# Second mixing product in three units of one PSUM bank, banks waited for one by one, rounds in another order

## The edit

- The second mixing product (S4, 4L2, 4L3) becomes three units of one bank each, every one with its own Relu on ScalarE and its own add-and-min on VectorE; the add to the modes stays one operation after the third.
- A unit waits, for each of its banks, for the one engine that read this bank last, by a count; the first mixing product's evictions count one by one. Most units may now wrap around the end of the eight banks, where they skipped to bank 0 before.
- S2 is split in two units (S2M, S2R), with each emptied by ScalarE.
- The order in a round changes in phases A and C: phase A is one round shorter, S4 and TA follow S3 at other distances, S1 and 6A are spread in twos over more rounds, and the join of phase C (J) has a place of its own in the list.
- The two buffers of hidden values change places, so that the channel matrices fwd_c, which lie over one of them, lie over that of the even quads. Their load waits for quad 18's second product; before it waited for quad 19's.

```diff
 PREP_OPERANDS, PREP_STEPS = 10, 18
 PREP_ROUND = 7
-A_ROUNDS, C_ROUNDS = QUADS + 4, QUADS + 3
+A_ROUNDS, C_ROUNDS = QUADS + 3, QUADS + 3
...
 def first_transform_round(p):
-    return 1 if p == 1 else 6 if p == 2 else 11
+    return 5 * p - 5
 
 
 def flip_round(p):
-    return 5 * p + 10
+    return 5 * p + (9 if p < PASSES - 2 else 10)
+
+
+def flip_rate(p):
+    return 2 if p < PASSES - 2 else 4
 
 
 def last_inverse_round(p):
     return 5 * p + 9
 
 
+def flips(r):
+    found = []
+    for p in range(PASSES - 1):
+        v = flip_rate(p) * (r - flip_round(p))
+        if 0 <= v < PASS_PAIRS * FLIP_UNITS:
+            found += [("6A", p, (v + i) // FLIP_UNITS, (v + i) % FLIP_UNITS) for i in range(flip_rate(p))]
+    return found
+
+
 def order():
+
     o = [("S1", 0, v) for v in range(S1_UNITS)]
     for r in range(A_ROUNDS):
         if r < QUADS:
-            o += [("S2", r)]
-        if 0 <= r - 3 < QUADS:
-            o += [("TA", r - 3)]
-        for p in range(PASSES - 1):
-            if 0 <= r - flip_round(p) < PASS_PAIRS:
-                o += [("6A", p, r - flip_round(p), v) for v in range(FLIP_UNITS)]
+            o += [("S2M", r)]
+        o += flips(r)
+        if 0 <= r - 2 < QUADS:
+            o += [("S4", r - 2, j) for j in range(CHUNKS)]
+        if r < QUADS:
+            o += [("S2R", r)]
+        for p in range(1, PASSES):
+            v = 2 * (r - first_transform_round(p))
+            if 0 <= v < S1_UNITS:
+                o += [("S1", p, v), ("S1", p, v + 1)]
+        if 0 <= r - 1 < QUADS:
+            o += [("S3", r - 1)]
         if r == PREP_ROUND:
             o += [("PR",)]
-        if 0 <= r - 1 < QUADS:
-            o += [("S3", r - 1)]
-        for p in range(1, PASSES):
-            if 0 <= r - first_transform_round(p) < 2:
-                o += [("S1", p, S1_UNITS // 2 * (r - first_transform_round(p)) + v) for v in range(S1_UNITS // 2)]
-        if 0 <= r - 4 < QUADS:
-            o += [("5A", r - 4, 0), ("5A", r - 4, 1)]
-        if 0 <= r - 1 < QUADS:
-            o += [("S4", r - 1)]
-        if 0 <= r - QUADS - 2 < 2:
-            o += [("CF", 0, r - QUADS - 2)]
-    o += [("CF", 1, h) for h in range(2)]
+        if 0 <= r - 3 < QUADS:
+            o += [("5A", r - 3, 0), ("5A", r - 3, 1)]
+        if 0 <= r - 2 < QUADS:
+            o += [("TA", r - 2)]
+    o += [("CF", z, h) for z in range(2) for h in range(2)]
     for h in range(2):
         o += [("H1", 0, 2 * h), ("H1", 0, 2 * h + 1), ("H2", 0, h)]
     o += [("6A", PASSES - 1, g, v) for g in range(PASS_PAIRS) for v in range(FLIP_UNITS)]
@@ -168,55 +182,72 @@
             o += [("CF", z + 1, 1)]
         if z >= 2:
             o += [("CI", z - 2, 1)]
+            if z == ITEMS - 2:
+                o += [("J", 0)]
         o += [("H2", z, 1)]
     for r in range(C_ROUNDS):
         if r < QUADS:
             o += [("3L2", r)]
+        if r == 0:
+            o += [("CI", ITEMS - 2, 0), ("CI", ITEMS - 2, 1)]
         if 0 <= r - 1 < QUADS:
             o += [("3L3", r - 1)]
-        if r < 2:
-            o += [("CI", ITEMS - 2 + r, 0), ("CI", ITEMS - 2 + r, 1)]
+        if r == 0:
+            o += [("CI", ITEMS - 1, 0), ("CI", ITEMS - 1, 1)]
         if 0 <= r - 3 < QUADS:
-            o += [("5C", r - 3, 0), ("5C", r - 3, 1)]
+            o += [("5C", r - 3, 0)]
+        if r + 1 < QUADS:
+            o += [("J", r + 1)]
+        if 0 <= r - 3 < QUADS:
+            o += [("5C", r - 3, 1)]
         if r < QUADS:
-            o += [("4L2", r)]
-        if 0 <= r - 1 < QUADS:
-            o += [("4L3", r - 1)]
+            o += [("4L2", r, j) for j in range(CHUNKS)]
+        if 0 <= r - 2 < QUADS:
+            o += [("TC", r - 2)]
         for p in range(PASSES - 1):
             if 0 <= r - last_inverse_round(p) < S1_UNITS // 2:
                 o += [("6C", p, 2 * (r - last_inverse_round(p)) + v) for v in range(2)]
-        if 0 <= r - 2 < QUADS:
-            o += [("TC", r - 2)]
+        if 0 <= r - 1 < QUADS:
+            o += [("4L3", r - 1, j) for j in range(CHUNKS)]
     o += [("6C", PASSES - 1, v) for v in range(S1_UNITS)]
     return o
...
 class Plan:
-    VECTOR = {"PR"}
-    SCALAR = {"S2", "H1"}
-    BANKS = {"S2": 4, "S3": 4, "3L2": 4, "3L3": 4, "S4": 3, "4L2": 3, "4L3": 3, "TA": 3, "TC": 3}
-    BY_BANK = {"S3", "3L2", "3L3"}
+
+    ONE_EACH = (("act", (0,)), ("vec", (1,)))
+    MINIMUM = (("act", ()), ("vec", (0,)))
+    BLOCKS = tuple(("act" if b < ACT_BLOCKS else "vec", (b,)) for b in range(PASS_B))
+    TURN = (("act", (0, 1)), ("vec", (2,)))
+    EMPTIED = {"S1": ONE_EACH, "S2M": (("act", (0, 1)),), "S2R": (("act", (0, 1)),), "S3": BLOCKS, "3L2": BLOCKS,
+               "3L3": BLOCKS, "S4": MINIMUM, "4L2": MINIMUM, "4L3": MINIMUM, "TA": TURN, "TC": TURN, "5A": ONE_EACH,
+               "5C": ONE_EACH, "6A": ONE_EACH, "6C": ONE_EACH, "PR": (("vec", (0, 1)),), "CF": ONE_EACH, "CI": ONE_EACH,
+               "H1": (("act", (0, 1)),), "H2": (("act", ()), ("vec", (0, 1)))}
+    TOGETHER = {"S2M", "S2R", "TA", "TC", "PR", "H1", "H2"}
 
     def __init__(self):
         self.order = order()
-        self.unit = {key: n for n, key in enumerate(self.order)}
-        self.vec, self.act, v, a = {}, {}, 0, 0
-        self.banks, self.before, owner, at = {}, {}, {}, 0
+        self.unit, self.vec, self.act, self.banks, self.before = {}, {}, {}, {}, {}
+        done, at = {"act": 0, "vec": 0}, 0
+        last = [{} for _ in range(ALL_BANKS)]
         for key in self.order:
-            if key[0] not in self.SCALAR:
-                v += 1
-                self.vec[key] = v
-            if key[0] not in self.VECTOR:
-                a += 1
-                self.act[key] = a
-            n = self.BANKS.get(key[0], 2)
-            if at + n > ALL_BANKS and key[0] not in self.BY_BANK:
+            if key[0] == "J":
+                continue
+            self.unit[key] = len(self.unit)
+            copies = self.EMPTIED[key[0]]
+            n = 1 + max(b for _, banks in copies for b in banks)
+            if at + n > ALL_BANKS and key[0] in self.TOGETHER:
                 at = 0
-            self.banks[key] = [(at + i) % ALL_BANKS for i in range(n)]
+            banks = [(at + i) % ALL_BANKS for i in range(n)]
             at = (at + n) % ALL_BANKS
-            self.before[key] = sorted({owner[b] for b in self.banks[key] if b in owner}, key=self.unit.get)
-            for b in self.banks[key]:
-                owner[b] = key
+            self.banks[key] = banks
+            self.before[key] = {e: max(last[b][e] for b in banks if e in last[b])
+                                for e in ("act", "vec") if any(e in last[b] for b in banks)}
+            for engine, emptied in copies:
+                done[engine] += 1
+                (self.act if engine == "act" else self.vec)[key] = done[engine]
+                for b in emptied:
+                    last[banks[b]] = {engine: done[engine]}
...
         def hidden(slot):
-            at = SHRUNK_AT + QUAD_COLS + slot * HIDDEN_COLS
+            at = SHRUNK_AT + QUAD_COLS + (1 - slot) * HIDDEN_COLS
             return RA[0:ROWS, at:at + HIDDEN_COLS].rearrange("p (b n) -> p b n", n=N)
...
             for r in range(A_ROUNDS):
-                if 1 <= r and r + 2 < QUADS:
-                    wait_filled(sp, ("S2", r + 2 - BM_SLOTS))
-                    load_bm(r + 2)
                 if r == 0:
                     for k in range(X_PARTS // 2, X_PARTS):
                         load_x(1, k)
                 for p in range(1, PASSES):
-                    if 0 <= r - first_transform_round(p) < 2:
-                        for k in range(2 * (r - first_transform_round(p)), 2 * (r - first_transform_round(p)) + 2):
-                            store_stage(p, k, 4)
-                            if p + 1 < PASSES:
-                                load_x(p + 1, k)
-                if 0 <= r - 4 < QUADS:
+                    k = r - first_transform_round(p)
+                    if 0 <= k < X_PARTS:
+                        store_stage(p, k, 4)
+                        if p + 1 < PASSES:
+                            load_x(p + 1, k)
+                if 1 <= r and r + 2 < QUADS:
+                    wait_filled(sp, ("S2R", r + 2 - BM_SLOTS))
+                    load_bm(r + 2)
+                if 0 <= r - 3 < QUADS:
...
-                if r == 21:
-                    wait_filled(sp, ("S4", QUADS - 1))
+                if r == QUADS + 1:
+                    wait_filled(sp, ("S4", QUADS - 2, CHUNKS - 1))
                     sp.dma_start(fwd_c, fwd_c_dram).then_inc(fwd_loaded, 16)
...
             def take(key):
-                for before in plan.before[key]:
-                    wait_emptied(pe, before)
-                return [bank_of(key, i) for i in range(PASS_B)] if key[0] in plan.BY_BANK else unit(key)
+                before = plan.before[key]
+                if "vec" in before:
+                    pe.wait_ge(vec_emptied, before["vec"])
+                if "act" in before:
```

(119 more changed lines are left out.)

103 lines of the change are left out of this document (49 added, 54 removed).

## What the kernel has to compute

```python
def _L3_conv_ref(x, w1, b1, w2, b2):
    bias = x
    xf = jnp.fft.rfft2(x.astype(jnp.float32), axes=(1, 2), norm='ortho')
    xf = xf.reshape(B, H, W // 2 + 1, NUM_BLOCKS, BLOCK)      # 8 blocks of 48 channels
    xr, xi = (xf.real, xf.imag)
    o1r = jax.nn.relu(jnp.einsum('bhwni,nio->bhwno', xr, w1[0]) - jnp.einsum('bhwni,nio->bhwno', xi, w1[1]) + b1[0])
    o1i = jax.nn.relu(jnp.einsum('bhwni,nio->bhwno', xi, w1[0]) + jnp.einsum('bhwni,nio->bhwno', xr, w1[1]) + b1[1])
    o2r = jnp.einsum('bhwni,nio->bhwno', o1r, w2[0]) - jnp.einsum('bhwni,nio->bhwno', o1i, w2[1]) + b2[0]
    o2i = jnp.einsum('bhwni,nio->bhwno', o1i, w2[0]) + jnp.einsum('bhwni,nio->bhwno', o1r, w2[1]) + b2[1]
    o = _softshrink(jnp.stack([o2r, o2i], axis=-1), LAMBDA)
    out = jnp.fft.irfft2(jax.lax.complex(o[..., 0], o[..., 1]).reshape(B, H, W // 2 + 1, C), s=(H, W), axes=(1, 2), norm='ortho')
    return out + bias
```

## The kernel as it stood

| | us |
|---|---|
| time, median of 3 runs | 1062.28 (1054.16 to 1070.97) |
| the profiled execution's own time | 1065.55 |
| span of the profile | 1063.6 |
| PE busy | 866.7 (81%) |
| DVE busy | 537.4 (51%) |
| ACT busy | 411.8 (39%) |
| share of PE in the chain that ended last | 61% |
| mean granted TensorE clock | 0.91 |

### One profiled run, no edit

One profiled execution on the slowest core, in us unless ns is written; L12 is line 12 of the kernel. 1 busy time (PEld: TensorE's weight loads), 2 busy tenths in 40 slices (PEclk: granted clock), 3 DMA queues, 4 the chain that ended last, 5 costly groups with the idle time before them and its releaser, 6 DMA issues.

```text
span 1063.6 us, 18218 instructions
## 1 busy us (share of the span) xinstructions
PE 866.7 (81%) x7144; PEld 475.3 (45%) x7144; DVE 537.4 (51%) x776; ACT 411.8 (39%) x637; POOL 114.4 (11%) x195
## 2 busy tenths in 40 slices
PE   2788888899899783799999998888788878788843
PEld 1445545655665562363444443344344334344421
DVE  1144523244234352268677656566656566655631
ACT  1244434244345221144344433354344444434421
POOL 3022213022213210000010001100000000000001
PEclk8799979699799766899999999899899899989986
DMA  8796775468735955489334154225364448446464
GB/s 270 275 306 195 216 250 176 156 170 229 251 84 158 277 167 169 169 205 210 112 89 125 50 161 138 73 75 150 91 215 153 131 125 271 138 140 217 111 208 142
DMA packets 112933, 182.12 MB, mean 171 GB/s; under 512 B 21045, under 2 KB 98537, under 8 KB 111050
## 3 DMA queue, kind: packets, MB, share of 16 engines
q1 hardware_dynamic: 92530, 139.09, 44.3%
q0 software_dynamic: 17312, 39.41, 11.5%
q10 hardware_dynamic: 3008, 2.46, 0.9%
HBM read 101.60 MB, written 77.07 MB: 168 GB/s over the span
## 4 chain that ended last, share of the span: by engine, by line
PE 61%; DMA 11%; DVE 10%; ACT 9%; issue 4%; SPq 3%; ACTq 2%; POOL 1%; DVEq 0%
PE psum L993 12%; PE psum L1003 8%; PE psum L1034 8%; PE psum L1113 6%; PE psum L1089 6%; PE psum L1073 6%; PE psum L1046 5%; PE psum L1100 3%; DMA RG<-rows_along_h 3%; DVE RA L1466 3%; ACT RA L1290 3%; PE psum L977 2%; DVE RX L1466 2%; PE psum L982 2%; ACT RA L1284 2%
## 5 line engine op out<-in xcount | busy, mean ns | idle before, releaser
L1276 ACT ACTIVATE RD<-psum 128x384 f32<-128x384 f32 (+3 forms) x122 | 71.4, 585 | 124.8 <-PE psum L1034 43.1
L1034 PE MATMUL psum<-RD,const 64*128 64x384 f32 (+1 forms) x640 | 104.4, 437 | 6.1 <-DVE RD L1418 2.5
L906 POOL DMA_DIRECT2D spectrum<-RA x120 | 71.4, 601 | 306.0 <-DVE RA L1443 211.0
L1418 DVE COPY RD<-psum 128x384 f32<-128x384 f32 (+2 forms) x162 | 67.9, 443 | 67.7 <-PE psum L1034 55.6
L1284 ACT ACTIVATE RA<-psum,RW 112x448 f32<-112x448 f32 (+1 forms) x120 | 64.7, 611 | 90.0 <-PE psum L993 87.3
L1003 PE MATMUL psum<-RA,RW 112*32 112x448 f32 (+1 forms) x960 | 95.0, 529 | 2.1 <-ACT RA L1284 2.1
L1466 DVE SCALAR_TENSOR_TENSOR RA<-psum,RA 128x1344 f32<-128x1344 f32 (+1 forms) x30 | 44.3, 1477 | 90.8 <-ACT RA L1290 90.8
L1034 PEld LDWEIGHTS psum<-RD,const 64*128 64x128 f32 x640 | 62.3, 193 | 49.3 <-issue 27.7
L1276 ACT ACTIVATE RA<-psum 128x384 f32<-128x384 f32 (+2 forms) x72 | 48.1, 702 | 86.1 <-PE psum L982 61.2
L1073 PE MATMUL psum<-RG,RA 96*128 96x448 f32 (+3 forms) x160 | 64.1, 546 | 21.2 <-DMA RA<-fwd_c 21.2
L1046 PE MATMUL psum<-const,RG 128*96 128x66 f32 x512 | 62.6, 302 | 20.9 <-DMA RG<-rows_along_h 14.5
(11 more groups left out here) (109 smaller groups left out, 1177.8 us busy)
## 6 DMA issues: line engine op xcount, KB each, us to landing
RG<-rows_along_h SPq DMA_DIRECT2D x7, 3072.0 KB, 11.2
RX<-x SPq DMA_DIRECT2D x16, 768.0 KB, 7.8
rows_along_h<-RD SPq DMA_DIRECT2D x84, 144.0 KB, 3.0
rows_along_w<-RX SPq DMA_DIRECT2D x54, 192.0 KB, 4.0
rows_along_h<-RD SPq DMA_DIRECT2D x56, 168.0 KB, 2.9
out<-RA POOLq DMA_DIRECT2D x12, 768.0 KB, 6.7
RX<-spectrum SPq DMA_DIRECT2D x24, 336.0 KB
RX<-rows_along_w SPq DMA_DIRECT2D x12, 576.0 KB, 5.2
```

What stands on the lines that cost most here:

```text
L906: pool.dma_start(dst, by_chunk(modes_a(s))[rows, j]).then_inc(modes_stored[s % A_SLOTS], 16)
L1034: mm = nc.tensor.matmul(dst, matrices[a][rows], d[rows, ms[0]:ms[-1] + 1, a], start=a == 0, stop=a == 1)
L1276: return nc.scalar.activation(dst, src, ACT.Copy)
L1418: return nc.vector.tensor_copy(dst, src)
```

## Forecast, written ahead of the run

TensorE was taken to bound the kernel where the change acts. From 1062 us, 30 (phase C), 3 (channel matrices) and 10 (phase A) came off and 3 (start) was added: 1022 us, between 998 and 1048 us 8 times in 10.

## Measured

The kernel now needs 8.4% less time.

The changed kernel takes 970.35 us (median of 4 runs, 968.71 to 974.25) against 1062.12 us of the kernel before in the same rounds: a ratio of 0.9164, 95% interval 0.9104 to 0.9224. It was forecast at 1022 us, between 998 and 1048 us.

What follows compares the result with a forecast made beforehand.

Steps and rivals of the forecast that it cites:

- Busy time taken as fixed: Whole kernel: the change removes no arithmetic, and the sum counted only idle time and waits of TensorE, with no fall in busy time.
- TensorE idles 42 us in its rounds; I expect 30 us of it to go.: Phase C's rounds: 240 - 197.69 = 42 us idle; cutting the eviction chain into thirds and freeing banks singly removes 30 us.
- I count 10 us off: Phase A: of the other 48 us of idle time, 10 us go; part is image loads the order doesn't bring closer.
- 3 us of the wait for the channel matrices: End of phase A: of the 21.2 us wait for the channel matrices, 3 us were counted off.
- Most of this wait stays: Wait for the channel matrices, 21.2 us: still sent for only after a late 5A unit's stores, at the same distance from CF.
- At the start, 3 us lost.: Start: two S1 units now stand ahead of the second quad's work and may wait for x, costing 3 us.
- The way to the other side: Smaller operations crowd VectorE and ScalarE; phase A waits of about 2 us in 20 rounds leave about 1060 us; no separate chance.

## Afterwards

### Why the prediction was wrong

The direction, the bottleneck and the place of the larger gain were right, and the size was wrong: 1022 us was forecast, a gain of 40 us, and 970.35 us measured, a gain of 92 us. The step that failed most is that TensorE's busy time was taken as fixed: it fell by 41.3 us. The second is the idle time of phase C, which was counted over part of the phase.

In the profiled executions the kernel became 51 us shorter than forecast. Busy time makes 15.1 us of this in phase C and 23.7 us in phase A, the idle time of phase C 21.8 us more than the forecast, phase B 2.6 us, and the 3 us counted as lost at the start don't show in its 55 us. Against it stand 4.1 us less than forecast from the other waits of phase A, 6.6 us from the wait for the channel matrices and 4.4 us at the end.

**The main cause of the outcome** is the second mixing product in units of one bank together with an order made for them. Without the one-bank units, but with all else, the kernel took 1025.4 us; with them, but with both old orders, 1014.1 us; with both 970.4 us. The old chain was a second product of three banks, a Relu and an add-and-min over three banks each (1317 and 1477 ns on average), and only then the next user of the banks. In thirds (about 0.6 us per operation), the first Relu starts 1.1 us after the second product does and 1.4 us before it ends, where the whole one started after its end; the last bank is empty 1.4 instead of 3.1 us behind the product. TensorE's waits for the shrink in phase C, 28.8 us in two lines alone, fell to 0.5 us.

**Busy time taken as fixed.** This is the step that failed most. The sum counted idle time alone, and a fall of the busy time stood in it at nothing. TensorE's busy time fell by 41.3 us with the same products, 15.1 us of it in phase C, where the mean granted clock rose from 0.95 to 0.97, and 23.7 us in phase A, where it rose from 0.88 to 0.93. In the kernel before, a gap of 3.15 us ahead of the transposes, a group of transposes of 1.52 us and another gap of 0.77 us are followed by these stretches (start:end, length, busy time of the five engines; the third figure from the right is the granted clock):

```profile
839.80:844.40 4.60, 4.60 (x25) 2.24 (x29) 0.28 (x2) 0.14 (x1) 0.54 (x1) 0.50 0.73 255
844.40:847.00 2.60, 2.60 (x28) 1.13 (x20) 0.68 (x1) 1.68 (x3) 0.00 (x0) 0.88 0.55 190
```

At 0.50, the lower level of 1.2 GHz, 24 first products took 4.83 us; at 1.00, 2.4 GHz, 24 such products take 2.52 us in the same kernel (at 56.12 us). Of the 15.1 us that phase C lost in busy time, 13.7 us are in the first mixing product (108.2 to 94.5 us), the one that stood behind those gaps. Over the kernels before and after and ten that undo parts of the change, more idle time in phase C mostly goes with more busy time: 307.9 us busy at 68.5 us idle, 300.8 at 49.6, 297.2 at 36.0, 292.8 at 16.7. But it isn't a fixed price. With the order of phase C alone put back, 32.9 us were idle, 13 of the gaps between 1 and 2 us and only two longer, and the busy time was 292.4 us, no more than in the changed kernel with 16.7 us idle, of which 6.6 us are one gap. So some gaps cost a second time in slow products, as the rows above show for one of 3.15 us, and others don't; what divides them wasn't tried.

In phase A the total idle time says nothing of the busy time: 53.3 us idle went with 279.3 us busy (new orders, second product in three banks), and 48.5 us idle with 305.8 us in the kernel before. What goes with it is the clock. Cut in pieces of 2 us, phase A of the kernel before has 84 us with a granted clock below 0.75, that of the changed kernel 48 us, and the one with 279.3 us busy 40 us. Why the new order leaves fewer such pieces stays open. Filling two long waits with added products supports the part of the clock only weakly (2.8 us on the products behind one wait in two runs, 1.1 us in two others; the whole kernel 965.6 against 970.4 us with overlapping ranges).

**Phase C: "TensorE idles 42 us in its rounds; I expect 30 us of it to go."** This step is the second that failed. The stretch of 760 to 1000 us had been taken for phase C's rounds, but they run from 650.8 to 1027.2 us, and TensorE idled 68.5 us in them. Of these 51.8 us went, 76%, against the forecast share of 71%. So the share expected to go was nearly right, and the base that it was applied to was well over a third too small, because the phase was taken to begin 109 us later than it does and to end 27 us earlier. This step is short by 22 us, about 19 us of it through the base.

**Phase A: "I count 10 us off" of the other waits, and 3 us of the wait for the channel matrices.** The idle time of phase A fell by 5.9 us, near the forecast; its busy time made the difference, for 29.6 us in all. The wait for the channel matrices didn't shrink, it grew from 21.2 to 24.8 us. "Most of this wait stays" was right, but the reason given, the place in the queue, was only half of the story: cut in 96 rows and 1 row at the same place, the load landed in 8.7 us instead of 26.4 us, the wait was 7.1 us, and the kernel took 949.3 us; sent whole but 18 us earlier from ScalarE's queue, together with the mixing matrices, it left a wait of 2.7 us and the kernel took 945.8 us. The exchange of the two buffers, the part of the change aimed at this wait, shows no effect: undone alone the kernel took 968.9 us.

**"At the start, 3 us lost."** The second S3 product starts 1.5 us later (56.12 to 57.60 us), and TensorE's waits for x in the first 55 us rose from 6.8 to 10.7 us, so this small step had the right cause and some of the size. The end, which had been left out, lost 4.4 us: the last wait for an image rose from 16.9 to 20.6 us.

**The way to the other side,** that the smaller operations crowd VectorE and ScalarE, was a real danger in one place: with the old orders the one-bank units lengthened phase A, from 342.6 to 352.6 us with waits for whole units and from 330.2 to 353.4 us with waits bank by bank (single profiled executions, the second pair uncertain by some 14 us). The new order avoids it. Why the old one suffers isn't settled; TensorE's waits for ScalarE's evictions are longer there, but what holds ScalarE wasn't tried.

**What the parts are worth,** by medians: one-bank units 30 us under the old orders and 55 us under the new; the orders 18 us without the one-bank units and 44 us with them, of which 27 us are phase A's; waits bank by bank at most 4 us, within the spread of the runs; the looser wrap around the eight banks about 10 us under the old orders; the split of S2 and the counted evictions the rest, 5 to 7 us, not separated and hardly clear of the spread.

### What to carry to other kernels

Look up where a phase begins and ends before you count idle time in it, by the first and last instruction of one of its lines, and apply the expected share to the whole phase. Don't take the busy time of the engine that bounds the kernel as fixed: look for stretches with a low granted clock and products of the same shape that take twice as long, and give the range room for their going, for how much of it goes wasn't predictable from the idle time here. Cut a long eviction chain into pieces of one bank first and then order the units for these pieces, since of the 73 us that they gave together here, the pieces alone gave 30 us and the order alone 18 us; a finer wait count added nothing once the order left room. Look at how long a single transfer takes for its size before its place in a queue is blamed.

### What the runs showed of the hardware

- A load of 388 KB in 97 rows took 23.2 us (17 GB/s) from ScalarE's queue and 26.4 us from the sync queue; in 96 rows and 1 row it had landed in 8.7 us from the sync queue. One of 448 KB took 3.9 us in one run and 11.5 us in another. The extra row of this matrix was better sent for by itself: the kernel took 949.3 instead of 970.4 us.
- TensorE's granted clock was 0.50 for 4.6 us behind a gap of 3.15 us that had a short group of transposes and another 0.77 us gap behind it, and 24 first products took 4.83 us where such products take 2.52 us at a granted clock of 1.00. But in another order of phase C 32.9 us of idle time, all but 5.8 us in gaps of under 2 us, went with a busy time of 292.4 us, where 16.7 us of idle time, 6.6 us of them in one gap, went with 292.8 us.
- Splitting a Relu over 1344 columns (1317 ns) in three of 448 (about 613 ns each) costs ScalarE 0.52 us more per second product, and the add-and-min (1477 ns to 3 times 594 ns) 0.3 us on VectorE. Both had room for it (ScalarE 184.5 and VectorE 235.6 us busy of 309.5 us in phase C).
